# Weight transfers beside attention in small pieces on 8 Trainium2 cores: q and k weights, W1, W2

### What does this kernel compute?

```python
def attn(x, W_qkv, W_out):          # 16 heads of 64, causal
    qkv = jnp.einsum('bsd,ndh->bnsh', x, W_qkv)
    q, k, v = jnp.split(qkv, 3, axis=-1)
    attn = softmax(jnp.einsum('bnqh,bnkh->bnqk', q, k) / sqrt(64) + causal_mask)
    out = jnp.einsum('bnqk,bnkh->bnqh', attn, v)
    out = out.reshape(B, -1, S)
    return jnp.einsum('bds,nhd->bsd', out, W_out)
def ffn(x, w1, b1, w2, b2):         # 1024 -> 4096 -> 1024
    h = relu(x @ w1 + b1)
    return h @ w2 + b2
x = x + attn(layernorm(x), W_qkv, W_out)
x = x + ffn(layernorm(x), w1, b1, w2, b2)
```

### What does the change do?

Before, whole loads and conversions were issued where their buffers came free. Now an attention step (`pe_s`) releases each piece. A q and k load of 1 MB from the third on becomes four pieces of 32 partitions, in four successive steps, in which no conversion is issued. Twelve, not sixteen, conversions of 256 KB are made whole ahead of attention; the remaining ones go one per step from step 10 on. The load of b2 comes after all of them. Each of the first two W1 tiles goes in 8 pieces of 16 partitions in the steps from 242 and from 299, W2's first quarter in 16 pieces in the steps from 315. W2's second and third quarters are issued after the last product with v, and its last quarter goes in four pieces, each behind one of the W1 loads 2 to 5 of the feed-forward part.

```diff
--- before.py
+++ after.py
@@ -30,10 +30,20 @@
-EARLY, CAST0 = 16, 64
-WHOLE = {0: (0, 8), 2: (8, EARLY)}
-QUARTERS = {5: (4 * EARLY, 80), 6: (80, 120), 7: (120, 256)}
-N1CAST, N2CAST = EARLY + 4 * (32 - EARLY), 128
+EARLY = 12
+WHOLE = {1: (0, 8), 2: (8, EARLY)}
+N1CAST = EARLY + 4 * (32 - EARLY)
+WQK_AT = {first + i: (n, i) for n, first in ((3, 2), (4, 6), (5, 60), (6, 100), (7, 140)) for i in range(4)}
+CAST_AT = dict(zip((n for n in range(10, NSTEP) if n not in WQK_AT), range(4 * EARLY, 256)))
+B2_AT = max(CAST_AT) + 1
+W1_AT, W2_AT = (242, 299), 315
+WPIECE = 8
 STATS0 = {270: (0, 0), 271: (1, 0), 272: (2, 0), 273: (3, 0),
@@ -215,7 +225,7 @@
         wv1_in, wv7_in = sem("wv1_in"), sem("wv7_in")
         wqk0_in = sem("wqk0_in")
         wqk_in = [sem(f"wqk_in{i}") for i in range(4)]
-        w1_cast, w2_cast = sem("w1_cast"), sem("w2_cast")
+        w1_cast, w2_cast = sem("w1_cast"), [sem(f"w2_cast{i}") for i in range(2)]
         w1b_in = [sem(f"w1b_in{i}") for i in range(2)]
         w2b_in = [sem(f"w2b_in{i}") for i in range(4)]
         b2_in, y_out = sem("b2_in"), sem("y_out")
@@ -241,6 +251,18 @@
         dve_h1, dve_y = sem("dve_h1"), sem("dve_y")
         pool_b2, pool_ones = sem("pool_b2"), sem("pool_ones")
+        def w1b_done(n):
+            return 16 * (WPIECE + n // 2)
+        def w2b_done(i):
+            return {0: 16 * 2 * WPIECE, 1: 16, 2: 16, 3: 64}[i]
+        def wqk_done(pair):
+            return {1: 16, 2: 16, 3: 64, 4: 64, 5: 16 + 64, 6: 16 + 64, 7: 64 + 64}[pair]
         def at(ins, of, value):
@@ -270,15 +292,29 @@
                     AP(w1b_d, (n % 8) * 128 * DC * 512, [[DC * 512, 128], [1, DC * 512]]),
                 ).then_inc(w1b_in[n % 2], 16)
             e.wait_ge(w1_cast, 16 * N1CAST)
             for n in range(2):
                 e.wait_ge(pe_f, 24 + 4 * n)
-                w1_load(n)
-            e.wait_ge(w2_cast, 16 * N2CAST)
+                for i in range(WPIECE):
+                    e.wait_ge(pe_s, W1_AT[n] + i + 1)
+                    e.dma_start(
+                        AP(wstage, 16 * i * 8 * 1024 + 4 * n * 1024, [[8 * 1024, 16], [1, DC * 512]]),
+                        AP(w1b_d, (n * 128 + 16 * i) * DC * 512, [[DC * 512, 16], [1, DC * 512]]),
+                    ).then_inc(w1b_in[n], 16)
+            e.wait_ge(w2_cast[0], 16 * 64)
             e.wait_ge(pe_vl, 4)
-            for i in range(4):
-                if i == 2:
-                    e.wait_ge(pe_pv, NSTEP)
+            for i in range(2 * WPIECE):
+                e.wait_ge(pe_s, min(W2_AT + i // 2 + 1, NSTEP))
+                p, half = i // 2, i % 2
+                e.dma_start(
+                    AP(lnf_sb, 16 * p * 16 * D + half * 4 * D, [[16 * D, 16], [1, 4 * D]]),
+                    AP(w2b_d, 16 * p * NWW * D + half * 4 * D, [[NWW * D, 16], [1, 4 * D]]),
+                ).then_inc(w2b_in[0], 16)
+            e.wait_ge(w2_cast[1], 16 * 64)
+            e.wait_ge(pe_pv, NSTEP)
+            for i in range(1, 3):
                 buf = lnf_sb if i < 2 else w2hi_sb
                 e.dma_start(
                     AP(buf, (i % 2) * 8 * D, [[16 * D, 128], [1, 8 * D]]),
@@ -288,6 +324,12 @@
                 for n in range(8 * g + 2, min(8 * g + 10, 8 * NG)):
                     e.wait_ge(pe_f1, 4 * (n - 2) + 4)
                     w1_load(n)
+                    if n < 6:
+                        r = 32 * (n - 2)
+                        e.dma_start(
+                            AP(w2hi_sb, r * 16 * D + 8 * D, [[16 * D, 32], [1, 8 * D]]),
+                            AP(w2b_d, r * NWW * D + 24 * D, [[NWW * D, 32], [1, 8 * D]]),
+                        ).then_inc(w2b_in[3], 16)
                 for i in range(8 * g, 8 * g + 8):
                     e.wait_ge(dve_y, i + 1)
                     e.dma_start(
@@ -298,9 +340,9 @@
             for c in range(TC):
                 e.wait_ge(x_in[c], 16)
             for i in range(4):
-                e.wait_ge(w2b_in[i], 16)
+                e.wait_ge(w2b_in[i], w2b_done(i))
             for i in range(2):
-                e.wait_ge(w1b_in[i], 16 * 16)
+                e.wait_ge(w1b_in[i], w1b_done(8 * NG - 2 + i))
             e.wait_ge(y_out, 16 * 8 * NG)
         def gpsimd(e):
@@ -316,7 +358,6 @@
             def cast_quarter(i):
-                e.wait_ge(pe_s, CAST0 + i - 4 * EARLY + 1)
                 if i < 128:
                     k, dc, r = i // 16, i % 16 // 2, 64 * (i % 2)
                     e.dma_start(
@@ -328,7 +369,20 @@
                     e.dma_start(
                         AP(w2b_d, r * NWW * D + ww * D, [[NWW * D, 32], [1, D]]),
                         AP(w2_d, (ww * 128 + r) * D, [[D, 32], [1, D]]),
-                    ).then_inc(w2_cast, 16)
+                    ).then_inc(w2_cast[ww // 16], 16)
+            def wqk_piece(n, i):
+                if i == 0:
+                    if n <= 4:
+                        e.wait_ge(pe_v, 2 * TC)
+                    else:
+                        e.wait_ge(pe_f, 4 * (n - 4))
+                e.dma_start(
+                    AP(wstage, 32 * i * 8 * 1024 + 2 * ((n - 1) % 4) * 1024,
+                       [[8 * 1024, 32], [1, DC * 256]]),
+                    AP(wqk_d, (n * 128 + 32 * i) * DC * 256, [[DC * 256, 32], [1, DC * 256]]),
+                ).then_inc(wqk_in[(n - 1) % 4], 16)
             e.dma_start(identb[:, :], identf_d.ap()).then_inc(cst_in, 16)
             e.memset(
@@ -352,23 +406,24 @@
                 wv7_sb[:, :, :],
                 AP(wv_d, 128 * DC * 512 + 384, [[DC * 512, 128], [512, DC], [1, 128]]),
             ).then_inc(wv7_in, 16)
-            for i in range(*WHOLE[0]):
-                cast(i)
-            for n in range(1, NPAIR):
-                if n <= 4:
-                    e.wait_ge(pe_v, TC if n <= 2 else 2 * TC)
-                else:
-                    e.wait_ge(pe_f, 4 * (n - 4))
+            for n in range(1, 3):
+                for i in range(*WHOLE[n]):
+                    cast(i)
+                e.wait_ge(pe_v, TC)
                 e.dma_start(
-                    slotap(2 * ((n - 1) % 4), [[1, DC * 256]]),
+                    slotap(2 * (n - 1), [[1, DC * 256]]),
                     AP(wqk_d, n * 128 * DC * 256, [[DC * 256, 128], [1, DC * 256]]),
-                ).then_inc(wqk_in[(n - 1) % 4], 16)
-                if n == 4:
+                ).then_inc(wqk_in[n - 1], 16)
+            for n in range(B2_AT + 1):
+                if n in WQK_AT:
+                    e.wait_ge(pe_s, n + 1)
+                    wqk_piece(*WQK_AT[n])
+                elif n in CAST_AT:
+                    e.wait_ge(pe_s, n + 1)
+                    cast_quarter(CAST_AT[n])
+                elif n == B2_AT:
+                    e.wait_ge(pe_s, n + 1)
                     e.dma_start(b2_sb[:, :], AP(b2_d, 0, [[0, 128], [1, D]])).then_inc(b2_in, 16)
-                for i in range(*WHOLE.get(n, (0, 0))):
-                    cast(i)
-                for i in range(*QUARTERS.get(n, (0, 0))):
-                    cast_quarter(i)
             e.wait_ge(b2_in, 16)
             for c in range(TC):
                 e.wait_ge(dve_ln, TC + 4 * (c // 4) + 4)
@@ -376,13 +431,14 @@
             e.wait_ge(cst_in, 16)
             e.wait_ge(mask_in, 16)
             e.wait_ge(w1_cast, 16 * N1CAST)
-            e.wait_ge(w2_cast, 16 * N2CAST)
+            for i in range(2):
+                e.wait_ge(w2_cast[i], 16 * 64)
             for i in range(4):
                 e.wait_ge(wout_in[i], 16)
             e.wait_ge(wv1_in, 16)
             e.wait_ge(wv7_in, 16)
-            for i in range(4):
-                e.wait_ge(wqk_in[i], 32 if i < 3 else 16)
+            for n in range(4, NPAIR):
+                e.wait_ge(wqk_in[(n - 1) % 4], wqk_done(n))
         def tensor(e):
             def transposes(buf, bank):
@@ -448,7 +504,7 @@
                 turn, dc = u // 8, u % 8
                 done = 4 * (pair - 1) + g
                 if m == 0:
-                    e.wait_ge(wqk_in[(pair - 1) % 4], 16 * ((pair - 1) // 4 + 1))
+                    e.wait_ge(wqk_in[(pair - 1) % 4], wqk_done(pair))
                 if u == 0 and done == 0:
                     e.wait_ge(act_qk, 8)
                 for isk in range(2):
@@ -634,7 +690,7 @@
                 for ww in range(NWW):
                     n = NWW * g + ww
                     if ww % 4 == 0:
-                        e.wait_ge(w1b_in[(n // 4) % 2], 16 * (n // 8 + 1))
+                        e.wait_ge(w1b_in[(n // 4) % 2], w1b_done(n // 4))
                     for dc in range(DC):
                         mm = e.matmul(
                             bankap(ww % 4, TF),
@@ -657,7 +713,7 @@
                     c2, dh = (i // 2) % 4, i % 2
                     for ww in range(NWW):
                         if i == 0 and ww % 8 == 0:
-                            e.wait_ge(w2b_in[ww // 8], 16)
+                            e.wait_ge(w2b_in[ww // 8], w2b_done(ww // 8))
                         if i == 8 * g and ww >= 28:
```

### What does the profiler show before the change?

The page is one execution under the profiler, slowest core; times in us unless marked ns, Lnnn a source line. Parts: engine busy times, 40 slices in busy tenths (PEclk is TensorE's granted clock), DMA queues, the critical chain, the costliest instruction groups (busy, mean ns, idle before and its releaser), DMA issues.

```text
span 857.8 us, 21148 instructions; the slowest of 8 cores (846.2 to 857.8 us)
## 1 busy us (share of the span) xinstructions
PE 805.3 (94%) x9296; PEld 413.1 (48%) x9296; DVE 336.2 (39%) x621; ACT 325.3 (38%) x420; POOL 155.1 (18%) x245
## 2 busy tenths in 40 slices
PE   2999989989899998996999999999999999999998
PEld 1445445655455554664444444444444444444443
DVE  4660344454444643654653105530046410244200
ACT  3563579979799997894010000100000100000000
POOL 0133000445455552002140000400002100000000
PEclk9999999999999998996999999999999999999999
DMA  8999941488857673017644012441123411044010
GB/s 267 298 146 117 118 68 28 46 92 81 93 72 84 79 112 56 3 52 242 250 147 147 37 44 86 147 142 73 37 74 147 147 74 37 37 148 147 14 49 37
DMA packets 32987, 87.44 MB, mean 102 GB/s; under 512 B 6400, under 2 KB 15616, under 8 KB 27904
## 3 DMA queue, kind: packets, MB, share of 16 engines
q0 software_dynamic: 20224, 24.21, 24.2%
q1 hardware_dynamic: 12672, 61.89, 20.8%
HBM read 101.35 MB, written 25.17 MB: 147 GB/s over the span
## 4 chain that ended last, share of the span: by engine, by line
PE 89%; ACT 3%; issue 3%; DVE 2%; DMA 1%; DVEq 0%; SPq 0%; ACTq 0%
PE arena L639 26%; PE arena L663 26%; PE arena L456 11%; PE arena L539 9%; PE arena L513 7%; PE arena L412 5%; ACT p_sb L744 2%; PE arena L433 2%; PE arenab L390 2%; PE arena L560 1%; DMA x_sb<-x 1%; DVE obf_sb L815 1%; ACT lnf_sb L685 1%; PE arena L489 1%; DVE lntm_sb L770 0%
## 5 line engine op out<-in xcount | busy, mean ns | idle before, releaser
L744 ACT ACTIVATE p_sb<-arena 128x1024 bf16<-128x1024 f32 (+1 forms) x320 | 261.3, 913 | 33.2 <-PE arena L513 27.4
L639 PE MATMUL arena<-lnf_sb,wstage 128*128 128x512 bf16 x1024 | 225.5, 381 | 2.2 <-ACT lnf_sb L685 1.3
L639 PEld LDWEIGHTS arena<-lnf_sb,wstage 128*128 128x128 bf16 x1024 | 99.9, 98 | 121.7 <-issue 3.8
L456 PE MATMUL arena<-lnf_sb,wstage 64*128 64x512 bf16 x896 | 137.2, 385 | 2.5 <-issue 2.5
L896 DVE TENSOR_SCALAR h_sb<-arena,b1c_sb 128x512 bf16<-128x512 f32 x128 | 95.5, 746 | 107.2 <-PE arena L639 106.4
L539 PE MATMUL arena<-v_all,p_sb 64*128 64x65 bf16 x4352 | 113.9, 192 | 12.2 <-issue 9.5
L513 PE MATMUL arena<-qpair,kpair 64*128 64x512 bf16 (+3 forms) x640 | 114.4, 354 | 4.8 <-ACT p_sb L744 4.1
L663 PE MATMUL arena<-lnf_sb,h_sb 128*128 128x512 bf16 x512 | 115.7, 379 | 0.0
L663 PE MATMUL arena<-w2hi_sb,h_sb 128*128 128x512 bf16 x512 | 115.7, 379 | 0.0
L539 PEld LDWEIGHTS arena<-v_all,p_sb 64*128 64x128 bf16 x4352 | 91.4, 95 | 48.8 <-PE arena L539 17.6
L910 DVE TENSOR_TENSOR x_sb<-arena,x_sb 128x512 f32<-128x512 f32 x32 | 22.1, 692 | 198.6 <-PE arena L663 198.6
(11 more groups left out here) (49 smaller groups left out, 401.1 us busy)
## 6 DMA issues: line engine op xcount, KB each, us to landing
wstage<-w1b SPq DMA_DIRECT2D x32, 1024.0 KB, 4.8
x_sb<-x SPq DMA_DIRECT2D x16, 512.0 KB, 19.9
w2b<-w POOLq DMA_DIRECT2D x128, 64.0 KB, 2.8
y<-x_sb SPq DMA_DIRECT2D x32, 256.0 KB, 2.0
w1b<-w POOLq DMA_DIRECT2D x16, 256.0 KB
w1b<-w POOLq DMA_DIRECT2D x64, 64.0 KB
lnf_sb<-w2b SPq DMA_DIRECT2D x2, 2048.0 KB, 13.8
w2hi_sb<-w2b SPq DMA_DIRECT2D x2, 2048.0 KB, 22.2
```

Source lines behind the costliest of these rows:

```text
L456: mm = e.matmul(bankap(6 + isk), AP(wstage, r * 8192 + ((pair - 1) % 4) * 2048 + dc * 256 + isk * 128, [[8 * 1024, 64], [1, 128]]), lnf_sb ...
L639: mm = e.matmul(bankap(ww % 4, TF), AP(wstage, 4 * ((n // 4) % 2) * 1024 + dc * 512 + (ww % 4) * 128, [[8 * 1024, 128], [1, 128]]), lnf2_s ...
L744: at(e.activation(AP(p_sb, (n % NP) * 1024, [[NP * 1024, 128], [512, 2], [1, w]]), AP(arena, 2 * (n % 2) * 512 + off, [[AR, 128], [512, 2] ...
```

### What were the times without the change?

| what | value |
|---|---|
| time, median of 3 runs | 857.68 us |
| profiled execution: span of the slowest core (7) | 857.8 us |
| spans of the 8 cores | 846.2 to 857.8 us |
| median of die 0, of die 1 | 854.9 us, 853.1 us |
| TensorE matmul busy (PE) | 805.3 us, 94% |
| ScalarE busy | 325.3 us, 38% |
| VectorE busy | 336.2 us, 39% |
| chain that ended last, by engine | PE 89%, ACT 3%, issue 3%, DVE 2%, DMA 1% |
| mean granted TensorE clock of core 7 | 0.982 |

### What was expected?

TensorE (94% busy) was taken to bound the kernel. W1 stop 5.9 us plus half of the other 12.9 us, 6.4, made 12.3 us, less 1 us for new stops: 846.5 us, predicted as 847, range 839 to 855.

### Faster or slower?

The edit hardly moved the run time (-0.29%).

Measured in 20 runs each, the changed kernel takes 853.80 us (median) and the kernel before 855.83 us. The ratio is 0.9971, with a 95% interval of 0.9961 to 0.9982: faster, by 0.3%. (In some executions the cores of one die run at a lower clock and take longer; the medians are over all runs, while the ratios, and the readings of single cores, leave such runs and cores out.)

The account below looks back on a forecast made before the run.

Parts of the forecast that it names:

- four stops of TensorE with nothing to wait for: In attention, on the chain that ends last: 3.47, 1.77, 2.55 and 2.54 us, 10.3 us together.
- 8.5 us lost to the lower clock behind them: After the attention stops: losses of 1.7 and 3.4 us read, 1.7 us assumed for each of the two others.
- new small stops: Among the conversions, now spread over more steps: 1 us taken off the gain.
- the term for W2: W2 transfers: the prediction names no cost or gain for them; its sum has no such term.
- the sum 5.9 + 6.4 - 1 us: Attention: W1 stop with clock loss 5.9 us, half of the other 12.9 us 6.4, less 1 for new stops.
- behind a megabyte of weights: Attention: TensorE's instruction fetches share DMA engines with large q, k and W1 loads and wait behind them; 10.3 us of stops.
- the stop at 320 us: Attention, after the first whole W1 load: 2.5 us plus 3.4 us of clock loss, expected to go almost wholly.
- way to the other side: Attention: conversions filling queues cause stops, pieces add collisions; one more stop with clock loss makes 863 us; slower has chance 0.07.
- fetches of TensorE's instructions standing behind weight transfers: Attention: the assumed mechanism of the stops, instructions fetched by the same DMA engines as the weights; 10.3 us of stops.

### Why was the prediction right in part, and wrong in size?

**The cause of the outcome.** The prediction gave 847 us, 11 us less than before. The change is faster by only 0.3% (853.80 against 855.83 us) because two effects of nearly 1% each work against each other. Its attention part (q, k and W1 loads and conversions) brings the feed-forward part forward by 11.1 us a core (384.5 instead of 395.6 us); its W2 part makes what follows 6.8 us longer, because TensorE waits 6.2 instead of 1.5 us a core for a W1 tile that queues behind W2, and the clock is low behind that wait. With the W2 part undone the kernel has a ratio of 0.9892 to the kernel before; the W2 part alone, in the kernel before, has 1.0088.

**Right in sum: the stops.** The prediction took its gain from four stops of TensorE with nothing to wait for, 10.3 us on core 7, and from 8.5 us lost to the lower clock behind them, 18.8 us in all. It expected 12.3 us of that back, less 1 us for new small stops: 11.3 us. Core 7 reached the feed-forward part 13.7 us earlier, and the eight cores did so 11.1 us earlier in the mean. The size is partly luck, as two terms erred against each other. All the stops went, not part of them (stops of 0.8 us and more fell from 9.7 to 0.9 us a core), and with them all the clock loss (on core 7 from 8.5 to 0.0 us); but of these 10.5 + 8.5 = 19.0 us on core 7 only 13.7 reached the start of the feed-forward part. Why the other 5 did not is open. Core 7 was also no typical core: the mean clock loss before was 4.9 us.

**Wrong: the step that failed** is the term for W2, which the sum 5.9 + 6.4 - 1 us put at nothing, without a reason. It priced the transfers beside attention and left out that the same change cuts and delays W2, and what queues behind it. W1's third tile is issued when TensorE has finished the first, about 9 us into the feed-forward part, and it has only the time of the second tile to land. W2 is then still under way: the DMA engines moved only 125 GB/s for the pieces of the first quarter, and the second quarter, before issued early, now waits for the pieces and for the last product with v. The tile takes 12.3 us to land on core 7, and TensorE waits 6.2 us a core instead of 1.5. With the lower clock behind the wait this makes 6.8 us, against the nothing of the sum. The prediction could have seen the danger: one core of the kernel before already waited 3.3 us for the third W1 tile.

**What makes the pieces slow.** Each is 16 adjacent partitions of 8 KB. With 16 rows from every eighth partition (and every eighth row of DRAM) in each, landing fell from 7.0 to 2.7 us in the median, and the ratio from 0.9971 to 0.9930. With the first two quarters whole and early again, and the last still behind the W1 loads, it was 0.9883: the third thing that the W2 part does, moving the last quarter, costs nothing that shows. Between 0.9930 and 0.9883 lies what the late second quarter and the issue in pieces cost together; no run takes them apart. The Trainium skill (SBUF — State Buffer, section "Door 1: The DMA port swizzle") says that the rate of a transfer depends on how many of 16 ports its partitions reach, and gives 104 GB/s for partitions 0 to 15 and 328 GB/s for all 128, at 1 MB. By that rule, the trace agrees: 120 to 126 GB/s for pieces of 16 adjacent partitions, 339 GB/s for whole quarters.

**Half wrong: why the stops go.** The prediction laid them to the size of single transfers, "behind a megabyte of weights". The runs show that size is the smaller part. W1 in pieces alone removes the stop at 320 us, but gives 0.9983 (not told from 1); q and k in pieces alone give 0.9995. With the new schedule (12 whole conversions instead of 16 ahead of attention, then one a step as before but from step 10 instead of 64, none beside the q and k loads, ended at step 229 instead of 255 and so before the W1 loads, and b2 last) and every q, k and W1 transfer whole, the ratio is already 0.9915, against 0.9886 with the pieces on the same chip. The intervals of these two overlap, but the mean spans of the eight cores do not leave it open: 851.7 us before, 845.4 with the new schedule and whole transfers, 843.4 with the pieces too. So 6.3 us come with the schedule and 2.0 with the size. A whole W1 load with no conversions beside it makes no stop of 0.8 us, so the stop at 320 us needed both, the large transfer and the conversions. The stop near 109 us stayed with q and k in pieces behind sixteen whole conversions (1.5 to 3.5 us), was 1.3 to 2.4 us with twelve of them and whole loads, and with twelve and pieces it was at most 2.6 us, on some cores gone. Which part of the schedule does it (fewer whole conversions ahead, their earlier start and end, the pauses, or the steps of the loads) no run takes apart. The prediction named this as its way to the other side ("the stops depend on how long the conversions fill the queues"), but took it as a loss; the change moved the conversions out of the way of the loads, and it was a gain.

**Argued, not shown:** that the stops are fetches of TensorE's instructions standing behind weight transfers, as the prediction read them. It fits that the engine waits for nothing in the program and that the stops move or go with the traffic. The queue named instruction carried 73 packets, 1.20 MB, before and after, 16.4 KB each. The Trainium skill (Runtime: NRT & Kernel Launch, section "Instruction fetch mechanics") says that it is refilled in blocks of 16 KiB and that crossing one is mostly hidden. The size agrees with the trace. If the reading is right, "mostly hidden" does not hold under load: stops of up to 4.3 us stood on the chain before.

**The way to the other side** gave 863 us, from a new stop of 2.5 us in attention with its clock loss. None came (the longest on any core is 1.7 us); the loss came from W2, where the prediction did not look.

### What carries over to other kernels?

When a change moves transfers, follow every byte to the next load that queues behind it, and price that load's deadline: here a W1 tile had the time of one tile's matmuls to land, 6.7 us, and took 12.3. Cut a transfer into pieces so that the rows of each are spread over the partitions, not a block of 16 adjacent ones. If TensorE stops with nothing to wait for, look at the sum of traffic in that stretch, background conversions included, before blaming the one large transfer in front of it.

### What did the runs show of the hardware?

- Pieces of 128 KB into 16 adjacent partitions hold the DMA engines 100% busy at 120 to 126 GB/s; transfers of 2 MB into 128 partitions move 339 GB/s at the same share. A DMA share near 1 thus does not say how many bytes are moved.
- Such pieces with rows on every eighth partition land in 2.7 us instead of 7.0 us (medians).
- TensorE stops for 1 to 4 us, with no wait that the profile shows, while weight loads and conversions run: 9.7 us a core in attention before the change, 0.9 after. Behind the stops the clock falls, and that cost 4.9 us a core before, 0.1 after. On core 1 the granted clock over the stretch from 310 to 325 us was 0.87 with such a stop and 1.00 without, that is, part of it at 1.2 instead of 2.4 GHz.
- A wait in the feed-forward part costs more than itself: on core 7, behind 5.6 us without work, the clock was 0.57 over 4 us, 1.7 us more. A wait of 2.0 us on the same core with the W2 part undone had no fall behind it (1.00 from 398 to 430 us).
